# An opening without bias products, self-attention in halves of heads, and left-over query rows on all partitions

## The chip, the cores and the metric

One Trainium2 chip, eight cores. Each core computes one of the eight batch rows with the same program, and no core waits for another. The metric is the device time in microseconds of the slowest core. Three runs of the kernel before took 332.32, 336.35 and 336.51 us; their median is 336.35.

## What is computed

Four transformer blocks in a row on x (100 rows of width 128 for a batch row), each with a cross-attention to a context of 1444 rows of width 96. All is float32.

```
x = x + attention(x Wq, ctx Wk, ctx Wv) Wo + bo              # 16 heads of 8, no bias on q, k, v
x = x + self64(LN(x)); x = x + cross64(LN(x), ctx); x = x + GEGLU(LN(x))
x = LN(x + self8(x));  x = LN(x + cross8(x, ctx));  x = LN(x + mlp(x))
x = x + self8_causal(LN(x)); x = x + cross8_masked(LN(x), ctx); x = x + mlp(LN(x))
```

The first block's query has no bias; the queries of the third and fourth have one. Softmax subtracts the maximum of each row of scores.

## The kernel before, in words

The program is written out by hand for the engines: TensorE (PE), VectorE (DVE), ScalarE (ACT), GpSimd (POOL) and a DMA queue (SP). Every engine runs its own list in order, and semaphores order the lists among one another.

**Opening.** TensorE runs nine products on zeros (L1295, two instructions each) while the first DMAs fly, then waits for the weights of the first copies of the keys and for the context. `rep_pe` makes the copies of the keys (L415); ScalarE rounds them (L420) and VectorE takes the difference (L424). `cross8_pe` for n = 0 then projects the queries. In `cross_q_pe` two products (L496, L501) first write a bias row, which is zero for this block, and the weights add to it (L497, L504, L505).

**An eight-wide cross-attention** (`cross8_pe`, three times, n = 0, 1, 2). 1600 query rows (16 heads by 100) are scored against 1444 keys only for the maximum of each row: twelve tiles of 128 rows and one left-over tile of 64, each in three pieces of 482, 482 and 480 keys, 39 units in all. TensorE makes a unit (L531, left-over ones L533) in one of three banks, VectorE reduces it to a maximum (L679). The left-over units are the tenth to twelfth in the order. After the units of a group of heads follows a chain of small operations on VectorE (`negated_maxima`, L702 to L714), which writes the negated maxima as a high and a low part, and TensorE turns them (`nm_pe`, L544, L545). Four such chains belong to a cross-attention, one for each group. From then on the scores are made again with the keys on the partitions (L552), ScalarE takes the exponential (L648) and TensorE multiplies by the values (L562), while the units of the later groups go on.

For n = 0 the list `START` puts one more piece of work behind each of the first units: four products for the keys (L446), three copies for the left-over rows (L415, then L420 on ScalarE and L424 on VectorE), and after the ninth to eleventh unit the values (L330). VectorE also rounds two constants there (L682, L683).

**GpSimd** in the opening takes differences for the keys (L378), builds tiles of queries (L660), and prepares the fourth stage (`cross1_pool`): it splits the context in a high and a low part (L1235, L1238), waits for a DMA and splits the second layout of the context (L1240, L1243), then splits the bias rows (L1248 to L1257). It waits for the low parts of the second, third and fourth chain of maxima (`nm_low` 3, 4, 5) before L1238, L1243 and L1251.

**An eight-wide self-attention** (`self8_pe`, n = 1, 2). All 16 heads are scored in four banks, VectorE takes one maximum over all of them (L950), TensorE turns it (L889), VectorE adds it to the queries (L953), the scores are made again (L900), ScalarE takes the exponential in two halves of heads (L935), and the products with the values (L910), the copies (L957) and the turning back (L918) go in the same halves. `warm` puts products nobody reads (L256, two instructions each) between the steps.

## Time and profile before

| what | before |
|---|---|
| median of the runs | 336.35 us |
| profiled execution | 332.61 us |
| its span on the slowest core (core 3) | 330.8 us |
| spans of the eight cores | 325.8 to 330.8 us |
| TensorE busy, weight loads | 94%, 74% |
| VectorE, ScalarE, GpSimd busy | 58%, 50%, 19% |
| chain that ended last | TensorE 73%, VectorE 18%, ScalarE 5%, DMA 3% |

The profiled execution lies 1.8 us above its span, and 3.7 us below the median of the runs. A busy TensorE is not one at its peak; its clock, as granted, is given beside. Idle time of the other engines costs nothing by itself.

### The profile page before, as it was taken

Reading aid. Unit: us, or ns where it says so; the run is one execution under the profiler, and the core shown is the slowest. Engines: PE = TensorE matmul, PEld = TensorE weight load, DVE = VectorE, ACT = ScalarE, POOL = GpSimd, SP = SyncE. Lnnn points to the kernel's source line nnn. Section 1 sums busy time; section 2 is a strip of 40 time slices with the busy share of each in tenths; the row PEclk is TensorE's granted clock in tenths of the full one; section 3 lists DMA queues with packets and bytes.
Section 4 is the critical chain, followed back from the end, with each engine's and each line's share of the span. In section 5 each row is a group of like instructions: output and inputs, shape, how many; then the busy total and the mean of one; then the engine's idle time right before and its main releaser. Section 6 shows DMA issues by size and latency. Waiting matters only on the chain.

```text
span 330.8 us, 7414 instructions; the slowest of 8 cores (325.8 to 330.8 us)
## 1 busy us (share of the span) xinstructions
PE 309.5 (94%) x3003; PEld 245.8 (74%) x3003; DVE 191.8 (58%) x410; ACT 166.2 (50%) x413; POOL 62.7 (19%) x64
## 2 busy tenths in 40 slices
PE   6998999899997999999999889899989999999987
PEld 5466676779885788878787769677778878767676
DVE  3369874527296877876533428976332345887431
ACT  1254877326266867577427123477821211377743
POOL 9046608400300000000006923000000702000000
PEclk9679999999997999999999999999999999999999
DMA  6209980000440000000006970000000682000000
GB/s 146 82 0 203 310 351 4 4 0 2 179 188 0 0 2 1 0 2 1 2 0 240 191 136 13 0 3 2 3 5 0 112 182 46 2 2 0 3 4 6
DMA packets 4565, 20.07 MB, mean 61 GB/s; under 512 B 1877, under 2 KB 2153, under 8 KB 4020
## 3 DMA queue, kind: packets, MB, share of 16 engines
q1 hardware_dynamic: 3392, 18.32, 19.0%
q0 software_dynamic: 832, 1.14, 2.4%
q8 instruction: 24, 0.39, 0.5%
q10 hardware_dynamic: 308, 0.14, 0.2%
q14 instruction: 9, 0.07, 0.1%
HBM read 12.32 MB, written 0.05 MB: 37 GB/s over the span
## 4 chain that ended last, share of the span: by engine, by line
PE 73%; DVE 18%; ACT 5%; DMA 3%; issue 2%; SPq 0%; DVEq 0%; ACTq 0%
DVE mx L679 8%; PE PS L562 8%; PE PS L552 8%; PE PS L1134 8%; PE PS L1116 6%; PE PS L256 6%; PE PS L531 5%; PE PS L1101 5%; PE PS L265 3%; DMA W<-in_w 3%; PE PS L278 2%; PE PS L330 2%; DVE mx L1210 2%; PE PS L868 1%; PE PS L544 1%
## 5 line engine op out<-in xcount | busy, mean ns | idle before, releaser
L679 DVE TENSOR_REDUCE mx<-PS 128x1 f32<-128x482 f32 (+3 forms) x117 | 69.5, 649 | 14.6 <-PE PS L531 14.5
L648 ACT ACTIVATE PT<-PS 128x400 f32<-128x400 f32 x144 | 60.2, 513 | 10.3 <-PE PS L552 9.8
L531 PE MATMUL PS<-Kcat,Qbd 128*128 128x482 f32 (+1 forms) x108 | 48.4, 453 | 0.6 <-DVE mx L679 0.2
L552 PE MATMUL PS<-Qbd,Kcat 128*128 128x400 f32 x144 | 47.1, 376 | 1.6 <-ACT Qbd L640 0.8
L256 PE MATMUL PS<-const 128*128 128x112 f32 x276 | 42.3, 277 | 0.6 <-ACT sK L932 0.6
L256 PEld LDWEIGHTS PS<-const 128*128 128x128 f32 x276 | 38.1, 192 | 2.9 <-issue 1.2
L552 PEld LDWEIGHTS PS<-Qbd,Kcat 128*128 128x128 f32 x144 | 24.8, 181 | 13.4 <-ACT PT L648 8.6
L1210 DVE TENSOR_REDUCE mx<-PS 128x1 f32<-128x482 f32 (+3 forms) x39 | 24.9, 654 | 11.7 <-PE PS L1116 11.7
L1221 DVE TENSOR_TENSOR Pl<-PS,Ph 128x512 fp32r<-128x512 f32 (+4 forms) x39 | 25.8, 662 | 6.5 <-ACT Ph L1177 6.3
L1171 ACT ACTIVATE P<-PS,shift 128x482 f32<-128x482 f32 (+1 forms) x36 | 23.7, 660 | 11.4 <-DVE shift L1217 11.3
L562 PE MATMUL PS<-PT,Vaug 128*32 128x100 f32 (+1 forms) x1152 | 29.1, 251 | 0.0
L1177 ACT ACTIVATE Ph<-PS 128x512 fp32r<-128x512 f32 (+4 forms) x39 | 22.4, 578 | 11.8 <-PE PS L1101 11.5
L562 PEld LDWEIGHTS PS<-PT,Vaug 128*32 128x32 f32 (+1 forms) x1152 | 24.5, 110 | 5.0 <-issue 2.7
L531 PEld LDWEIGHTS PS<-Kcat,Qbd 128*128 128x128 f32 x108 | 21.0, 194 | 6.9 <-DVE mx L679 3.5
L1134 PE MATMUL PS<-Ph,nhl 128*96 128x512 f32 (+1 forms) x72 | 23.5, 407 | 0.0
L1101 PEld LDWEIGHTS PS<-const,P 128*128 128x128 f32 (+1 forms) x144 | 18.1, 141 | 6.0 <-issue 0.7
L1101 PE MATMUL PS<-const,P 128*128 128x128 f32 (+1 forms) x144 | 22.2, 278 | 0.0
L691 DVE RECIPROCAL rec<-PS 128x100 f32<-128x100 f32 (+1 forms) x9 | 8.9, 990 | 22.2 <-PE PS L582 22.2
L1116 PE MATMUL PS<-ch,Qh 128*128 128x482 f32 (+3 forms) x39 | 17.7, 453 | 2.0 <-ACT P L1171 2.0
L297 ACT ACTIVATE sq<-PS 128x100 f32<-128x100 f32 x9 | 2.3, 254 | 33.9 <-PE PS L265 33.9
L365 POOL MEMSET nms<- 100x512 f32 x1 | 0.5, 529 | 85.2 <-DVE y L307 85.2
L1116 PE MATMUL PS<-ch,Ql 128*128 128x482 f32 (+3 forms) x39 | 15.3, 393 | 0.0
(232 smaller groups left out, 498.5 us busy)
## 6 DMA issues: line engine op xcount, KB each, us to landing
Kcat<-kh SPq DMA_DIRECT2D x22, 180.5 KB, 3.8
W<-in_w SPq DMA_DIRECT2D x1, 2944.0 KB, 10.4
wc<-in_w1c SPq DMA_DIRECT2D x1, 2688.0 KB, 17.9
ws<-in_w1s SPq DMA_DIRECT2D x1, 2048.0 KB, 12.2
Kcat<-kl SPq DMA_DIRECT2D x11, 180.5 KB, 3.8
W<-in_w SPq DMA_DIRECT2D x1, 1920.0 KB, 8.8
Kleft<-kh POOLq DMA_DIRECT2D x16, 45.1 KB, 4.6
W<-in_w SPq DMA_DIRECT2D x2, 320.0 KB, 8.5
```

Source lines behind the costliest of these rows:

```text
L256: pe.matmul(PS[:, bank, 0:112], ident, const[:, 0:112], start=True, stop=True, skip_group_check=True)
L531: last = pe.matmul(out, Qbd[:, t // 3, q0:q0 + 128], Kcat[:, t // 3, part], start=True, stop=True)
L552: pe.matmul(PS[0:TC[c], 4 + k % 3, 0:GQ], Kcat[:, g, TO[c]:TO[c] + TC[c]], Qbd[:, g, :], start=True, stop=True).then_inc(sem("st"), 1)
L562: last = pe.matmul(PS[32 * j:32 * j + 32, 7, S * g:S * (g + 1)], Vaug[0:TC[c], c, VE * h:VE * h + 32], PT8[0:TC[c], k % RING, S * j:S * (j ...
L648: act.activation(PT8[0:TC[c], k % RING, :], PS[0:TC[c], 4 + k % 3, 0:GQ], ACT.Exp, scale=S8)\
L679: dve.tensor_reduce(mx8[0:rows8(t), t, k:k + 1], PS[0:rows8(t), i % 3, 0:MC[k]], AX.X, ALU.max)\
L1101: last = pe.transpose(PS[0:TC[c], turn_bank(u), col + 128 * j:col + 128 * j + r], p1_of(4 * g + j)[0:r, TO[c]:TO[c] + TC[c]], ident[0:r, 0:r])
L1116: last = pe.matmul(PS[0:rows1(i), bank1(s), 0:MC[s % 3]], ql[:, q], cc[:, part1(s % 3)], start=(a == 0), stop=(a == 2))
L1134: last = pe.matmul(PS[0:C, 6 + g % 2, 0:width1(g)], n_[0:TC[c], c, :], x_[0:TC[c], u % SPLITS, col:col + width1(g)], start=(c == 0 and a = ...
L1171: act.activation(p1_of(i)[0:r, part1(u % 3)], PS[0:r, bank1(u), 0:MC[u % 3]], ACT.Exp, scale=S64, bias=shift1[0:r, i:i + 1], accum_out=sum ...
L1210: dve.tensor_reduce(mx1[0:r, i, s % 3:s % 3 + 1], PS[0:r, bank1(s), 0:MC[s % 3]], AX.X, ALU.max)\
L1221: last = dve.tensor_tensor(Pl[0:rows, u % SPLITS, lo:hi], PS[0:rows, turn_bank(u), lo:hi], Ph[0:rows, u % SPLITS, lo:hi].bitcast(F32), ALU ...
```

## The change

In the opening, 17 products on zeros are made in place of nine, the two bias products and the wait for the bias rows go, and the two constants are rounded on ScalarE. Six more warming products stand behind the twelfth to fourteenth unit of the first cross-attention. The left-over rows take two units in place of three: the tile of their queries has zeros on both sides, so that two products put the scores of two different quarters of the keys on the upper and the lower 64 partitions of one bank; the maxima of the lower half are then moved up by a product, for which TensorE waits. These two units come before the ninth unit, and both wait for all three copies of the left-over keys. GpSimd splits the bias rows after the second chain of maxima, L1238 follows after the third, and the splits of the second layout after the fourth. In the eight-wide self-attention the maximum, its turning, the addition and the second scores go in halves of heads, in other banks, with four warming products between the two turnings, and four in place of two between the two products with the values.

```diff
@@ -35,6 +35,9 @@
+UNITS8 = UNITS - 1
+KC = [362, 362, 360, 360]
+KO = [0, 362, 724, 1084]
...
@@ -247,7 +251,7 @@
-        WARM_START = 9
+        WARM_START = 17
...
@@ -467,17 +471,17 @@
-        LEFT_UNITS = [3 * (QT - 1) + k for k in range(3)]
-        UNIT_ORDER = list(range(9)) + LEFT_UNITS + list(range(9, 3 * (QT - 1)))
+        LEFT_UNITS = [3 * (QT - 1) + k for k in range(2)]
+        UNIT_ORDER = list(range(8)) + LEFT_UNITS + list(range(8, 3 * (QT - 1)))
+        LEFT_SEEN = UNIT_ORDER.index(LEFT_UNITS[1]) + 1
...
-        END[0] += 3
...
-            return 0 if i < END[0] + AHEAD + 1 else 4 * NT if i == UNITS else (i - END[0] - AHEAD) * NT // 9
+            return 0 if i < END[0] + AHEAD + 1 else 4 * NT if i == UNITS8 else (i - END[0] - AHEAD) * NT // 9
...
@@ -492,17 +496,13 @@
-            if n == 0:
-                pe.matmul(PS[:, 4, 0:S], rowbias("qr0", 5), ind(5, S), start=True, stop=False, skip_group_check=True)
-            pe.matmul(PS[:, 4, 0:S], wcol(n, "qr", 0), src[:, :], start=False, stop=True, skip_group_check=True)\
+            pe.matmul(PS[:, 4, 0:S], wcol(n, "qr", 0), src[:, :], start=(n == 0), stop=True, skip_group_check=True)\
...
-                pe.matmul(PS[:, 3, S:GQ + LEFT], rowbias("qr0", 5), ind(5, GQ + LEFT)[:, S:GQ + LEFT], start=True, stop=False,
-                          skip_group_check=True)
...
-                pe.matmul(PS[:, 3, S * g:S * (g + 1)], wcol(n, "qr", g), src[:, :], start=False, stop=False, skip_group_check=True)
-            pe.matmul(PS[:, 3, GQ:GQ + LEFT], wcol(n, "ql"), src[:, S - LEFT:S], start=False, stop=True, skip_group_check=True)\
+                pe.matmul(PS[:, 3, S * g:S * (g + 1)], wcol(n, "qr", g), src[:, :], start=(n == 0), stop=False, skip_group_check=True)
+            pe.matmul(PS[:, 3, GQ:GQ + LEFT], wcol(n, "ql"), src[:, S - LEFT:S], start=(n == 0), stop=True, skip_group_check=True)\
...
@@ -517,7 +517,7 @@
-                pe.wait_ge(*at("rep_split", 0, 4 + k))
+                pe.wait_ge(*at("rep_split", 0, 6))
...
@@ -530,7 +530,11 @@
-                last = pe.matmul(out, Qleft[:, :], Kleft[:, part], start=True, stop=True)
+                for half in range(2):
+                    pair, at_ = KC[2 * k], KO[2 * k + half]
+                    lo = 64 * (1 - half)
+                    last = pe.matmul(PS[:, i % 3, 0:pair], Qleft[:, lo:lo + 128], Kleft[:, at_:at_ + pair],
+                                     start=(half == 0), stop=(half == 1))
...
@@ -591,8 +595,15 @@
+                if i == LEFT_SEEN:
+                    pe.wait_ge(*at("left_max", n, 1))
+                    pe.wait_ge(*at("qr_split", n, 2))
+                    pe.matmul(PS[0:64, 3, 508:509], ident[64:128, 64:128], nmboth[64:128, :], start=True, stop=True,
+                              skip_group_check=True).then_inc(sem("left_moved"), 1)
...
+                if n == 0 and len(START) <= i < END[0] + AHEAD:
+                    warm(pe, 6, 2)
...
@@ -627,6 +638,10 @@
+            if n == 0:
+                act.wait_ge(sem("const_in"), 16)
+                act.activation(identR[:, :], ident, ACT.Copy).then_inc(sem("turners"), 1)
+                act.activation(left16R[:, :], left16, ACT.Copy).then_inc(sem("turners"), 1)
...
@@ -670,19 +685,21 @@
-            dve.tensor_tensor(Qleft[:, :].rearrange("p (g e) -> p g e", g=4),
+            dve.wait_ge(sem("left_padded"), 1)
+            dve.tensor_tensor(Qleft[:, 64:128].rearrange("p (g e) -> p g e", g=4),
...
-                dve.tensor_reduce(mx8[0:rows8(t), t, k:k + 1], PS[0:rows8(t), i % 3, 0:MC[k]], AX.X, ALU.max)\
+                cols = MC[k] if t < QT - 1 else KC[2 * k]
+                dve.tensor_reduce(mx8[:, t, k:k + 1], PS[:, i % 3, 0:cols], AX.X, ALU.max)\
...
-                if n == 0 and i == 0:
-                    dve.tensor_copy(identR[:, :], ident).then_inc(sem("turners"), 1)
-                    dve.tensor_copy(left16R[:, :], left16).then_inc(sem("turners"), 1)
...
+                if i + 1 == LEFT_SEEN:
+                    dve.wait_ge(*at("max_read", n, LEFT_SEEN))
+                    dve.tensor_reduce(nmboth[:, :], mx8[:, QT - 1, 0:2], AX.X, ALU.max, negate=True).then_inc(sem("left_max"), 1)
...
@@ -698,8 +715,10 @@
-            for r, t in parts:
-                dve.tensor_reduce(nm8[r, t], mx8[r, t, :], AX.X, ALU.max, negate=True).then_inc(sem("nm_max"), 1)
+            dve.tensor_reduce(nm8[:, 3 * g:3 * g + 3], mx8[:, 3 * g:3 * g + 3, :], AX.X, ALU.max, negate=True).then_inc(sem("nm_max"), 1)
+            if g == 0:
+                dve.wait_ge(*at("left_moved", n, 1))
+                dve.tensor_tensor(nm8[0:64, QT - 1:QT], nmboth[0:64, :], PS[0:64, 3, 508:509], ALU.min).then_inc(sem("nm_max"), 1)
...
@@ -845,7 +864,9 @@
-        PV8 = (KB8, VB8)
+        TURN8 = (QB8, VB8)
+        PV8 = (4, 5)
+        BACK8, OT8, FILL8 = 3, 4, 7
...
@@ -855,10 +876,11 @@
-        def causal8(pe, m, turned):
+        def causal8(pe, bank, turned, half=None):
...
-            pe.matmul(four(PS[0:S, 4 + m, 0:GQ]), lhsT[:, :], rhs[:, :].unsqueeze(1).broadcast_to([S, 4, S]),
+            lo, count = (0, 4) if half is None else (2 * half, 2)
+            pe.matmul(four(PS[0:S, bank, S * lo:S * (lo + count)]), lhsT[:, :], rhs[:, :].unsqueeze(1).broadcast_to([S, count, S]),
...
@@ -872,7 +894,7 @@
-                    causal8(pe, m, False)
+                    causal8(pe, 4 + m, False)
...
@@ -883,25 +905,33 @@
-            warm(pe, NB8, 6)
-            pe.wait_ge(*at("s8_max", k, 1))
-            for i in range(4):
-                last = pe.transpose(PS[:, QB8, S * i:S * (i + 1)], nms[:, i, :], ident[0:S, 0:S])
-            last.then_inc(sem("s8_turned"), 1)
+            warm(pe, NB8, 4)
+            pe.wait_ge(*at("s8_vc", k, 1))
+            for a in range(2):
+                pe.wait_ge(*at("s8_max", k, a + 1))
+                for i in (2 * a, 2 * a + 1):
+                    last = pe.transpose(PS[:, TURN8[a], S * i:S * (i + 1)], nms[:, i, :], ident[0:S, 0:S])
+                last.then_inc(sem("s8_turned"), 1)
+                if a == 0:
+                    warm(pe, NB8, 4)
...
-                    causal8(pe, m, True)
+                    causal8(pe, 4 + m, True, 0)
+                for m in (1, 3):
+                    causal8(pe, m, True, 1)
...
-            pe.wait_ge(*at("s8_shifted", k, 1))
-            for i in range(4):
-                for m in range(4):
-                    r = slice(32 * m, 32 * m + 9)
-                    last = pe.matmul(PS[0:S, 4 + m, S * i:S * (i + 1)], sK[r, i, :], sQ[r, i, :], start=(n < 2), stop=True,
-                                     skip_group_check=True)
-            last.then_inc(sem("s8_scores"), 1)
-            warm(pe, NB8, 3)
-            pe.wait_ge(*at("s8_vc", k, 1))
+            for a in range(2):
+                pe.wait_ge(*at("s8_shifted", k, a + 1))
+                if n == 2 and a:
+                    for m in (0, 2):
+                        causal8(pe, m, True, 1)
+                for i in (2 * a, 2 * a + 1):
+                    for m in range(4):
+                        r = slice(32 * m, 32 * m + 9)
+                        last = pe.matmul(PS[0:S, 4 * (1 - a) + m, S * i:S * (i + 1)], sK[r, i, :], sQ[r, i, :], start=(n < 2), stop=True,
+                                         skip_group_check=True)
+                last.then_inc(sem("s8_scores"), 1)
...
@@ -911,15 +941,15 @@
-                    warm(pe, QB8, 2)
+                    warm(pe, FILL8, 4)
...
-                    last = pe.transpose(PS[0:S, NB8, 128 * i:128 * i + 128], osb[:, S * i:S * (i + 1)], ident)
+                    last = pe.transpose(PS[0:S, BACK8, 128 * i:128 * i + 128], osb[:, S * i:S * (i + 1)], ident)
...
-            warm(pe, QB8, 3)
+            warm(pe, FILL8, 3)
...
-            pe.transpose(PS[:, VB8, 0:S], sO[:, 0:128], ident[0:S, 0:S]).then_inc(sem("s8_oT"), 1)
+            pe.transpose(PS[:, OT8, 0:S], sO[:, 0:128], ident[0:S, 0:S]).then_inc(sem("s8_oT"), 1)
...
@@ -930,9 +960,9 @@
-            act.wait_ge(*at("s8_scores", k, 1))
...
-                act.activation(sPT[:, :, half8(a), :], PS[0:S, 4:8, 2 * S * a:2 * S * a + 2 * S].rearrange("p m (i q) -> p m i q", q=S),
+                act.wait_ge(*at("s8_scores", k, a + 1))
+                act.activation(sPT[:, :, half8(a), :], PS[0:S, 4 - 4 * a:8 - 4 * a, 2 * S * a:2 * S * a + 2 * S].rearrange("p m (i q) -> p m i q", q=S),
...
@@ -947,22 +977,25 @@
-            dve.tensor_reduce(dst, PS[0:S, 4:8, 0:GQ].rearrange("p m (i k) -> p m i k", k=S), AX.X, ALU.max, negate=True)\
-               .then_inc(sem("s8_max"), 1)
-            dve.wait_ge(*at("s8_turned", k, 1))
-            dve.tensor_tensor(sQ[:, 0:4, :], sQ[:, 0:4, :], four(PS[:, QB8, 0:GQ]), ALU.add).then_inc(sem("s8_shifted"), 1)
+            for a in range(2):
+                src = PS[0:S, 4:8, 2 * S * a:2 * S * a + 2 * S].rearrange("p m (i k) -> p m i k", k=S)
+                dve.tensor_reduce(dst[:, :, half8(a)], src, AX.X, ALU.max, negate=True).then_inc(sem("s8_max"), 1)
+            for a in range(2):
+                dve.wait_ge(*at("s8_turned", k, a + 1))
+                dve.tensor_tensor(sQ[:, half8(a), :], sQ[:, half8(a), :], four(PS[:, TURN8[a], 0:GQ])[:, half8(a), :], ALU.add)\
+                   .then_inc(sem("s8_shifted"), 1)
...
-            pv = PS[0:S, NB8, :].rearrange("p (h e) -> p h e", e=32)
+            pv = PS[0:S, BACK8, :].rearrange("p (h e) -> p h e", e=32)
...
-            dve.tensor_copy(sOT[:, 0, :], PS[:, VB8, 0:S]).then_inc(sem("s8_oTc"), 1)
+            dve.tensor_copy(sOT[:, 0, :], PS[:, OT8, 0:S]).then_inc(sem("s8_oTc"), 1)
...
@@ -1233,20 +1266,12 @@
-            pool.wait_ge(*at("nm_low", 0, 3))
-            pool.wait_ge(*at("ctx_split", 0, 1))
-            pool.tensor_tensor(cl[0:C, :], ctxT[0:C, :], ch[0:C, :].bitcast(F32), ALU.subtract).then_inc(sem("ctx_split"), 1)
-            pool.wait_ge(*at("cn_in", 0, 16))
-            pool.tensor_copy(nh, cn_raw[:, :, :]).then_inc(sem("cn_split"), 1)
-            pool.wait_ge(*at("nm_low", 0, 4))
-            pool.wait_ge(*at("cn_split", 0, 1))
-            pool.tensor_tensor(nl, cn_raw[:, :, :], nh.bitcast(F32), ALU.subtract).then_inc(sem("cn_split"), 1)
...
-            pool.wait_ge(*at("cn_split", 0, 2))
+            pool.wait_ge(*at("nm_low", 0, 3))
+            pool.wait_ge(*at("ctx_split", 0, 1))
...
-            pool.wait_ge(*at("nm_low", 0, 5))
...
@@ -1256,6 +1281,15 @@
+            pool.wait_ge(*at("nm_low", 0, 4))
+            pool.tensor_tensor(cl[0:C, :], ctxT[0:C, :], ch[0:C, :].bitcast(F32), ALU.subtract).then_inc(sem("ctx_split"), 1)
+            pool.wait_ge(*at("cn_in", 0, 16))
+            pool.wait_ge(*at("ctx_split", 0, 2))
+            pool.wait_ge(*at("nm_low", 0, 5))
+            pool.tensor_copy(nh, cn_raw[:, :, :]).then_inc(sem("cn_split"), 1)
+            pool.wait_ge(*at("cn_split", 0, 1))
+            pool.tensor_tensor(nl, cn_raw[:, :, :], nh.bitcast(F32), ALU.subtract).then_inc(sem("cn_split"), 1)
+            pool.wait_ge(*at("cn_split", 0, 2))
...
@@ -1297,8 +1331,8 @@
-            for name, count in (("w0q_in", 16), ("x_in", 16), ("rowb_in", 32)):
-                pe.wait_ge(sem(name), count)
+            for name in ("w0q_in", "x_in"):
+                pe.wait_ge(sem(name), 16)
...
@@ -1401,6 +1435,7 @@
+            dve.memset(Qleft[:, :].bitcast(F32), 0.0).then_inc(sem("left_padded"), 1)
...
```

## Rows read from the trace of the kernel before

**Rows 1.** spans of cores: us from first to last instruction, mean granted clock.
```profile
core 1: 329.6 us, clock 0.984
...
core 3: 330.8 us, clock 0.979
```

**Rows 2.** profile page, 40 slices of core 3: granted clock in tenths.
```profile
PEclk9679999999997999999999999999999999999999
```

**Rows 3.** order of time, L307 first time, cores 6, 0, 1, 3: start, length, engine, line.
```profile
62.44 0.27 DVE L307 TENSOR_SCALAR y<-xn,bias 128x100 f32<-128x100 f32 x1
...
65.26 0.27 DVE L307 TENSOR_SCALAR y<-xn,bias 128x100 f32<-128x100 f32 x1
...
67.45 0.27 DVE L307 TENSOR_SCALAR y<-xn,bias 128x100 f32<-128x100 f32 x1
...
67.59 0.27 DVE L307 TENSOR_SCALAR y<-xn,bias 128x100 f32<-128x100 f32 x1
```

**Rows 4.** order of time, opening of core 3, TensorE; in brackets idle time before.
```profile
4.43 1.90 PE L1295 MATMUL PS<-osb 128*128 128x228 f32 x9
...
8.38 1.02 PE L415 MATMUL PS<-ctxT,W 97*96 97x482 f32 x2 [2.05 <-DMA ctxT<-in_ctxT]
```

**Rows 5.** order of time, opening of core 0, TensorE.
```profile
7.29 1.78 PE L415 MATMUL PS<-ctxT,W 97*96 97x482 f32 x4
...
9.01 0.46 PE L496 MATMUL PS<-rowb 5*128 5x100 f32 x2
...
9.40 0.47 PE L497 MATMUL PS<-x,W 128*128 128x100 f32 x2
...
10.60 0.79 PE L501 MATMUL PS<-rowb 5*128 5x316 f32 x2
...
11.32 0.91 PE L504 MATMUL PS<-x,W 128*128 128x100 f32 x6
```

**Rows 6.** order of time, opening of core 6, TensorE.
```profile
10.58 0.47 PE L497 MATMUL PS<-x,W 128*128 128x100 f32 x2
```

**Rows 7.** order of time, core 0, first left units, TensorE.
```profile
18.47 0.97 PE L531 MATMUL PS<-Kcat,Qbd 128*128 128x482 f32 x2
...
22.60 0.73 PE L531 MATMUL PS<-Kcat,Qbd 128*128 128x482 f32 x2
...
24.58 0.45 PE L544 MATMUL PS<-identR,nmrow 128*98 128x128 f32 x3 [0.59 <-DVE nm L711]
```

**Rows 8.** order of time, core 0, last key split, VectorE.
```profile
19.82 0.70 DVE L424 SCALAR_TENSOR_TENSOR Kleft<-Kleft,bias,PS 96x480 fp32r<-96x480 f32 x1
```

**Rows 9.** order of time, core 0, casts of second to fourth chain of maxima, VectorE.
```profile
29.77 0.17 DVE L707 CAST nmrow<-nm 128x3 fp32r<-128x3 f32 x1
...
37.57 0.17 DVE L707 CAST nmrow<-nm 128x3 fp32r<-128x3 f32 x1
...
45.39 1.91 DVE L707 CAST nmrow<-nm 128x3 fp32r<-128x3 f32 x1
```

**Rows 10.** order of time, core 0, splits and copies on GpSimd.
```profile
30.22 3.28 POOL L1238 TENSOR_TENSOR cl<-ctxT,ch 96x1444 fp32r<-96x1444 f32 x1 [1.74 <-DVE nmrow L711]
...
44.64 2.63 POOL L1243 TENSOR_TENSOR nhl<-cn_raw,nhl 128x1152 fp32r<-128x1152 f32 x1
...
53.32 1.35 POOL L1257 CAST rowr<-rowb 5x1408 fp32r<-5x1408 f32 x1
```

**Rows 11.** stretch of core 0: length, busy of PE, PEld, DVE, ACT, POOL, clock.
```profile
48.00:50.00 2.00, 2.00 (x21) 1.32 (x24) 0.00 (x0) 1.36 (x4) 1.85 (x2) 0.50 0.00 0
```

**Rows 12.** order of time, core 3, second cross-attention, VectorE.
```profile
205.68 2.92 DVE L679 TENSOR_REDUCE mx<-PS 128x1 f32<-128x482 f32 x5 [0.32 <-PE PS L531]
```

**Rows 13.** order of time, core 3, self-attention of eight-wide heads, TensorE.
```profile
185.32 1.59 PE L256 MATMUL PS<-const 128*128 128x112 f32 x12
...
191.68 0.55 PE L910 MATMUL PS<-sPT,sV 100*32 100x100 f32 x16
```

**Rows 14.** order of time, core 3, same stretch, VectorE.
```profile
185.45 1.82 DVE L950 TENSOR_REDUCE nms<-PS 100x16 f32<-100x1600 f32 x1 [1.87 <-PE PS L883]
```

More of the change, by code:

```diff
@@ L100, in build @@
         Qbd = sb("Qbd", [128, 4, GQ], F32R)
-        Qleft = sb("Qleft", [128, 4 * LEFT], F32R)
+        Qleft = sb("Qleft", [128, 12 * LEFT], F32R)
         qh = sb("qh", [128, GQ + LEFT], F32R)
@@ L104, in build @@
         mx8 = sb("mx8", [128, QT, 3])
+        nmboth = sb("nmboth", [128, 1])
         nm8, nm2 = sb("nm8", [128, QT]), sb("nm2", [128, 2], F32R)
@@ L196, in build @@
             kproj=4, kh_done=4, kl_done=4, vproj=3, v_copied=4, ones_k=2, ones_v=1,
-            qr_full=2, qr_high=2, qr_split=2, qbd_first=2, qbd_last=3, smax=UNITS, max_read=UNITS, nm_max=5, nm_high=5, nm_low=5, nm_left=1, nmT=4,
+            qr_full=2, qr_high=2, qr_split=2, qbd_first=2, qbd_last=3, smax=UNITS8, max_read=UNITS8, left_max=1, left_moved=1, nm_max=5, nm_high=5, nm_low=5, nm_left=1, nmT=4,
             nm_split=4, st=4 * NT, exp8=4 * NT, pv8=4 * NT, pv_copied=4, sums8=3, rec8=3, on8=3,
@@ L200, in build @@
             self_turned=4, self_pt=4, self_pv=1, self_rec=1, self_norm=1, self_oT=1, self_oTc=2,
-            s8_q=1, s8_k=1, s8_v=1, s8_qc=1, s8_kc=1, s8_vc=1, s8_ones=1, s8_seen=1, s8_max=1, s8_turned=1, s8_shifted=1,
-            s8_scores=1, s8_exp=2, s8_pv=2, s8_pvc=2, s8_back=1, s8_rec=1, s8_norm=1, s8_oT=1, s8_oTc=1,
+            s8_q=1, s8_k=1, s8_v=1, s8_qc=1, s8_kc=1, s8_vc=1, s8_ones=1, s8_seen=1, s8_max=2, s8_turned=2, s8_shifted=2,
+            s8_scores=2, s8_exp=2, s8_pv=2, s8_pvc=2, s8_back=1, s8_rec=1, s8_norm=1, s8_oT=1, s8_oTc=1,
             ln_sq=1, ln_v=1, ln_std=1, ln_rec=1, ln_mul=1, y_ready=1)
```

## The prediction

> **What bounds the kernel now.** I read the spans of the cores first, since the slowest core alone is timed, then the granted clock, then the opening in order of time on several cores, then the stretches that the change touches. Core 3 ends at 330.8 us and core 1 at 329.6 [rows 1]. The page gives TensorE 73% of the chain that ended last, so what counts is when TensorE starts, where it waits, and its clock. That clock is granted at 2.4 GHz except in a few stretches: on core 3 in two slices of the opening and in the thirteenth, at 99 to 107 us [rows 2]. The lower level is 0.50, 1.2 GHz [rows 11].
>
> Where cores differ is seen at the first normalised tile, L307: 62.44 us on core 6, 65.26 on core 0, 67.45 and 67.59 on cores 1 and 3 [rows 3]. There are two causes.
> - On core 3 the products on zeros ended at 6.3 us and TensorE stood idle for 2.05 us until the context had landed [rows 4]; the half clock of rows 2 comes behind that. Core 6 had no such stretch and is 5.15 us ahead at L307.
> - On core 0 TensorE went from those products into the copies of the keys without idling [rows 5]. But the cast of its fourth chain of maxima took 1.91 us where the others take 0.17 [rows 9], while the subtraction on GpSimd ran from 44.64 to 47.27 [rows 10]. TensorE waited for it, and its clock was at 0.50 from 48 to 50 us [rows 11]. From query projection to L307 core 6 took 62.44 - 10.58 = 51.86 us [rows 3, 6]. Core 0 started at 9.40 [rows 5] and would be at 61.3; it is 4.0 us late.
>
> From L307 to the end core 1 takes 262.15 us, core 3 263.2 with the stretch in the thirteenth slice [rows 1, 3]. So I price one half-clock stretch there at 1.05 us.
>
> **The change, part by part.** The sum is for a core whose data come early, as on core 0, since that core pays for every product added.
>
> *Opening.* Nine instructions on zeros take 1.90 us at full clock, the last one's tail included [rows 4], so 0.19 to 0.21 each. Eight more products are 16 instructions, 3.1 us. On core 0 all of it delays the copies. The first bias product goes: 9.40 - 9.01 = 0.39 us [rows 5]. The query projection moves from 9.40 to 12.1. On core 3 the products would end at 9.4 in place of 6.3, the copies (9.01 - 7.29 = 1.72 us on core 0 [rows 5]) at 11.1: no idle stretch is left there, and I take its half clock as gone. The second bias product saves 11.32 - 10.60 = 0.72 us [rows 5]. The wait for the bias rows costs nothing either way: on a late core the query weights land last.
>
> *Two left units, first cross-attention.* Both now wait for all three copies of the left keys. The last is split on VectorE at 19.82 to 20.52 [rows 8], behind the seventh unit's maximum. TensorE makes the eighth and ninth unit from 18.47 [rows 7] and would reach a left unit at about 19.1, so it stands for 1.4 us, and the products for the values stand behind it. The six warming products are 12 instructions; twelve took 1.59 us [rows 13], 1.4 without the tail. They stand ahead of the turning products. With 0.1 for the product that moves the lower maxima this makes 2.9 us. Against it stands what TensorE idled: between the unit at 22.60 and the turning at 24.58 [rows 7] lie three units of about a quarter of a microsecond, so 1.2 us are free. Net 1.7 us later; the ends are 0 (all of it beside the chain of maxima) and 2.9. Nearest the rows is 1.7. VectorE's shorter maxima gain nothing here, as TensorE is the later one.
>
> *L307 afterwards:* 12.1 + 51.86 - 0.72 + 1.7 = 64.9 us on an early core, 63.9 on one like core 3.
>
> *GpSimd's order.* The split that met the cast now waits for the fourth chain. The 4.0 us of core 0 go, and are already left out, since the base is core 6. What is late next: the splits of the context would end soon after 50 us and are needed some 35 us later. No DMA is moved past another on SP or GpSimd.
>
> *Two left units, second and third cross-attention.* Five maxima take 2.92 us [rows 12], 0.57 apart. The maximum over 1600 elements takes 1.82 us [rows 14], about 1.1 ns an element, so 362 in place of 482 columns make 0.44. Three times 0.57 become two times 0.44, plus a small reduction (small operations take 0.17 [rows 9]) and its wait, 0.35: 0.48 us less. VectorE ends the waits there. Twice: 0.95. Ends: 0, where TensorE's new wait for that reduction is what counts, and 1.7 without its cost. The unit queued behind that wait is needed only after VectorE's next maximum.
>
> *Self-attention in halves.* The maxima take as long as before in sum; turning, addition and second scores of one half go beside the other. By halves of their lengths the first exponential starts about 0.5 us earlier. But the second product with the values, at 191.68 [rows 13], already waited for two warming products, and there are now four: by rows 13 two more products are four instructions, 0.45 us. That leaves 0.05. In the causal one six mask products of half width stand ahead of the first half in place of four, and two more between the halves; I put 0.15 us on top. Sum of both: 0.1 us later. Ends: 1.0 earlier (the halves gain all they can) and 0.6 later.
>
> *At nothing:* the two constants rounded on ScalarE (it waits for TensorE's first keys; without that cover two small operations, such as take 0.17 us on VectorE [rows 9]), and the zeros of the query tile on VectorE, which waits for the first copies.
>
> **Sum.** 64.9 + 262.15 - 0.95 + 0.1 = 326.2 us. The slowest of eight cores catches stretches at half clock; I take two, 2.1 us: 328.3. The profiled execution took 332.61 us for a span of 330.8, so 1.8 lie around it: **330.1 us**. That is 2.5 below the profiled execution, and 1.9% below the median of 336.35. What can be told from no change is about 2%, that is 329.6 us downwards and 343.1 upwards.
>
> **Rivals.**
> - *The opening costs less than I say*, 27%. If the idle time before the turning takes up stall and warming (0 for the 1.7) and the halves gain their 1.0, the sum is 327.3; with one stretch at half clock fewer 326.3. For it: VectorE ends the waits around 24 us. Against: the warming products stand ahead of the turning in TensorE's own list. Own range 326 to 329: faster.
> - *The half clock of the opening comes back*, 17%. The new stall of 1.4 us comes behind an opening that is otherwise dense, and on core 3 an idle 2.05 us was enough. At core 3's price of 5.15 us in place of one of 1.05 the time is 334.2: no difference.
> - *It lasts longer and makes the kernel slower*, 6%. Same place, the stall ahead of the first left unit. Half clock costs half its length where TensorE bounds. Beyond some 14 us of it the time passes 336.4, beyond 27 us 343: slower. For it: on core 3 TensorE stayed at half clock though it was busy. Against: core 3's ended within rows 2's two slices.
> - *GpSimd meets the third chain instead*, 5%. The casts of the second and third chain are 37.57 - 29.77 = 7.80 us apart [rows 9]. GpSimd starts 0.45 us behind the first, at 30.22 [rows 10], and the bias work took 54.67 - 47.27 = 7.4 us [rows 10]. It would end at 37.5, just ahead of the cast at 37.57. From an overlap on it decides, on every core, at up to core 0's 4.0 us: 334.1. The Trainium skill, page "SBUF — State Buffer", section "SBUF: two separate sides", says that VectorE and GpSimd share a pair of ports as an exclusive lock, held for a whole instruction, so that the other blocks fully. Rows 9 and 10 agree: the cast ended at 47.30, with the subtraction at 47.27. By that rule alone only the rest of the copy would be waited for here, and the sum would stay at 330.1.
>
> **How the numbers follow.** My forecast has 45%, with a range of its own from 328.6 to 331.6, about a quarter of it below 329.6. Faster: 27% and 12% of mine, 39%. Slower by over 2%: most of the 6%, 5%. Within 2%: 56%. The range of 326.5 to 334.8 leaves out the best of the first rival and all of the third, and holds the second and the fourth.
>
> **What would show it.** Right: no idle stretch and no half clock ahead of the copies on any core; L307 between 63.5 and 65.5 on all eight; the fourth cast back at 0.17 us; TensorE idle by 1 us or more ahead of the first left unit, on VectorE's split of the last copy; two maxima of 0.52 us where three of 0.65 stood; the second product with the values directly behind warming products. Wrong: L307 above 67 on some core, a long cast in the third chain, or the turning products waiting for VectorE by as much as before.

## The result and the profile after

The changed kernel takes **328.7 us** (median of 4 runs, 328.41 to 328.98) against 336.06 for the kernel before beside it; the ratio is 0.9889, with an interval of 0.9854 to 0.9925. So it is faster by 1.1%, more than the measurement is uncertain and less than the 2% that I asked for. All ratios here compare fast runs alone (neither die longer at a lower clock, and within 1.5% of the kernel's fastest run), so this one is not the quotient of the two medians, 0.978, and one run of a kernel below, at 349.88 us, counts in no ratio. The forecast was 330.1 us.

The profiled run took 328.83 us for a span of 327.0. Two cores of eight lost some of the clock, where [rows 1] has 0.979 and 0.984. The spans (us, mean granted clock):

```profile
core 2: 326.6 us, clock 0.995
...
core 4: 327.0 us, clock 1.000
...
core 6: 326.8 us, clock 0.995
```

The granted clock of the slowest core, 4, in 40 slices. The dips of [rows 2] are gone:

```profile
PEclk9999999999999999999999999999999999999999
```

The opening of core 4 on TensorE, in order of time (start, length, engine, line, operands; in brackets the idle time before and what ended it):

```profile
4.75 5.92 PE L1329 MATMUL PS<-osb 128*128 128x228 f32 x25
10.51 1.78 PE L419 MATMUL PS<-ctxT,W 97*96 97x482 f32 x4
12.13 0.36 PE L499 MATMUL PS<-x,W 128*128 128x100 f32 x2
...
14.58 0.46 PE L531 MATMUL PS<-Kcat,Qbd 128*128 128x482 f32 x1 [0.48 <-issue]
...
22.98 0.57 PE L536 MATMUL PS<-Kleft,Qleft 128*128 128x362 f32 x2 [1.55 <-DVE Kleft L428]
...
28.56 0.59 PE L260 MATMUL PS<-const 128*128 128x112 f32 x4
28.92 0.47 PE L548 MATMUL PS<-identR,nmrow 128*98 128x128 f32 x3
```

The zeros (L1329) run into the copies of the keys (L419) without the gap of [rows 4]. The query projection (L499) stands at 12.13. TensorE waits 1.55 us for VectorE's split (L428) ahead of the first left unit (L536), and the turning (L548) stands directly behind warming products (L260).

The fourth chain of maxima on core 4, first VectorE, then GpSimd. The cast of 1.91 us in [rows 9] is 0.17, and GpSimd begins the splits that it met [rows 10] behind it:

```profile
49.77 0.17 DVE L726 CAST nmrow<-nm 128x3 fp32r<-128x3 f32 x1
```

```profile
50.30 1.15 POOL L1289 CAST nhl<-cn_raw 128x1152 fp32r<-128x1152 f32 x1 [4.46 <-DVE nmrow L730]
51.53 2.67 POOL L1291 TENSOR_TENSOR nhl<-cn_raw,nhl 128x1152 fp32r<-128x1152 f32 x1
```

The first tile (now L311) on core 6, the earliest, and core 1. Where [rows 3] spreads over 5.15 us, all eight cores now lie between 64.42 and 65.89:

```profile
64.42 0.27 DVE L311 TENSOR_SCALAR y<-xn,bias 128x100 f32<-128x100 f32 x1
...
65.88 0.27 DVE L311 TENSOR_SCALAR y<-xn,bias 128x100 f32<-128x100 f32 x1
```

The early cores of before were at 62.4 and are later now, so the work itself did not get shorter up to here. What went are the mishaps of the slow cores: stretches at half clock (0.50, 1.2 GHz) and the long cast. The experiments ask which part of the change removed which.

### The profile page after: what moved, and what is told of

Same layout as the page of the kernel before. It is cut to its first block, busy times and chain, and to the rows that moved or that the text cites. A ratio compares the mean times of both kernels' runs of the same rounds, so it can differ in the third digit from the quotient of the medians.

```text
span 327.0 us, 7493 instructions; the slowest of 8 cores (325.7 to 327.0 us)
## 1 busy us (share of the span) xinstructions
PE 306.4 (94%) x3040; PEld 247.7 (76%) x3040; DVE 188.0 (57%) x413; ACT 166.4 (51%) x415; POOL 62.8 (19%) x64
## 4 chain that ended last, share of the span: by engine, by line
PE 78%; DVE 15%; ACT 5%; issue 2%; DVEq 0%; ACTq 0%
PE PS L566 8%; PE PS L556 8%; PE PS L1167 8%; PE PS L260 8%; DVE mx L696 7%; PE PS L531 6%; PE PS L1149 5%; PE PS L1134 5%; PE PS L269 3%; PE PS L1329 3%; PE PS L334 2%; PE PS L282 2%; DVE mx L1243 2%; PE PS L548 1%; PE PS L890 1%
## 5 line engine op out<-in xcount | busy, mean ns | idle before, releaser
L696 DVE TENSOR_REDUCE mx<-PS 128x1 f32<-128x482 f32 (+2 forms) x114 | 67.7, 644 | 15.2 <-PE PS L531 14.1
L531 PE MATMUL PS<-Kcat,Qbd 128*128 128x482 f32 (+1 forms) x108 | 46.6, 437 | 0.5 <-issue 0.5
L260 PE MATMUL PS<-const 128*128 128x112 f32 x288 | 43.9, 278 | 0.6 <-ACT sK L962 0.6
L260 PEld LDWEIGHTS PS<-const 128*128 128x128 f32 x288 | 39.4, 192 | 2.7 <-issue 1.2
L1243 DVE TENSOR_REDUCE mx<-PS 128x1 f32<-128x482 f32 (+3 forms) x39 | 24.9, 655 | 10.6 <-PE PS L1149 10.6
L531 PEld LDWEIGHTS PS<-Kcat,Qbd 128*128 128x128 f32 x108 | 20.2, 189 | 4.4 <-issue 1.9
L1149 PE MATMUL PS<-cl,Qh 128*128 128x482 f32 (+3 forms) x39 | 14.8, 381 | 0.0
## 6 DMA issues: line engine op xcount, KB each, us to landing
ws<-in_w1s SPq DMA_DIRECT2D x1, 2048.0 KB, 11.7
```

Of the source, the lines that this page charges most:

```text
L260: pe.matmul(PS[:, bank, 0:112], ident, const[:, 0:112], start=True, stop=True, skip_group_check=True)
L531: last = pe.matmul(out, Qbd[:, t // 3, q0:q0 + 128], Kcat[:, t // 3, part], start=True, stop=True)
L696: dve.tensor_reduce(mx8[:, t, k:k + 1], PS[:, i % 3, 0:cols], AX.X, ALU.max)\
L1149: last = pe.matmul(PS[0:rows1(i), bank1(s), 0:MC[s % 3]], ql[:, q], cc[:, part1(s % 3)], start=(a == 0), stop=(a == 2))
L1243: dve.tensor_reduce(mx1[0:r, i, s % 3:s % 3 + 1], PS[0:r, bank1(s), 0:MC[s % 3]], AX.X, ALU.max)\
```

## Experiments: which part removes which mishap

Each ratio is against runs of the kernel before on the same chip in the same session, which scatter more than those of the changed kernel: their medians over all runs were 334.48, 331.63 and 333.06 us in the three sessions.

**GpSimd's order put back.**

```
             pool.wait_ge(*at("ctx_split", 0, 1))
-            pool.tensor_copy(rowt[32:37, 0:wide], rowb[32:37, names]).then_inc(sem("bias_split"), 1)
+            pool.tensor_tensor(cl[0:C, :], ctxT[0:C, :], ch[0:C, :].bitcast(F32), ALU.subtract).then_inc(sem("ctx_split"), 1)
...
```

> The changed kernel with GpSimd's order of before: the two splits of the context ahead of the split of the bias rows. Theory (the order removed the collision): on one core at least a cast or a subtraction of the fourth chain of maxima takes over 1 us while GpSimd subtracts, TensorE waits for it, and the first tile there is later by 1 us, or by up to 4.5 where the half clock follows around 50 us; time 330 to 333. Rival (the casts come 2 us later than before in any case and no longer meet GpSimd): all fourth casts 0.17, no half clock around 50 us, time 328.7.

332.25 us, ratio 0.9994 (0.9963 to 1.0026): the whole gain is gone. The collision came on all eight cores, where before three had it: six casts of 2.19 to 2.51 us, one of 0.84, and a subtraction of 2.51. Core 3, VectorE, GpSimd, and the stretch behind it (length, busy time of PE, PEld, DVE, ACT, POOL, then the granted clock):

```profile
49.71 2.51 DVE L726 CAST nmrow<-nm 128x3 fp32r<-128x3 f32 x1
```

```profile
49.58 2.61 POOL L1276 TENSOR_TENSOR nhl<-cn_raw,nhl 128x1152 fp32r<-128x1152 f32 x1
```

```profile
54.00:56.00 2.00, 2.00 (x43) 1.71 (x34) 0.00 (x0) 1.14 (x4) 2.00 (x1) 0.58 0.00 0
```

The cast ends at 52.22, the subtraction at 52.19. TensorE waits 2.3 us more, then runs at half clock, which costs another 1.0: the first tile is at 68.83, 56.75 us behind the query projection where core 4 of the changed kernel takes 53.44. The Trainium skill, page "SBUF — State Buffer", section "SBUF: two separate sides", calls the port pair of the two engines an exclusive lock that is kept for the whole instruction; these rows agree, 2.51 us for a cast that takes 0.17 alone.

**GpSimd's new order alone, in the kernel before:** the same lines the other way round.

> The kernel before with one part of the change alone: GpSimd's new order. Theory (that order is the whole gain, and the half clock of the opening comes or stays away by chance): all fourth casts 0.17 us and no half clock around 48 us on any core; first tiles 62.4 to 63.5 where the opening has no half clock, 67.5 where it has; the time is then 62.4 to 63.5 + 262.2 + 1.8, and 1.4 more with a stretch near 98 us: 327 to 328.9. Rival (the longer chain of zeros is needed too): a half clock from about 11 us on at least one core, its first tile at 67.5, time 331.5.

331.67 us, ratio 1.0004 (0.9966 to 1.0043): nothing, and the rival was right in time and clock. All casts are 0.17, but three cores fell to half clock at 11.7 to 12.8 us, two near 27. The first tiles of the three are at 64.35 to 65.85, not at 67.5; in the profiled run the slowest core was another one, with a mishap told in the last section. On core 6 TensorE had not idled ahead of the copies; it waited 0.49 us for the bias rows:

```profile
9.02 0.43 PE L496 MATMUL PS<-rowb 5*128 5x100 f32 x2 [0.49 <-DMA rowb<-in_rowb]
```

```profile
12.00:14.00 2.00, 2.00 (x9) 1.66 (x8) 0.58 (x2) 0.43 (x1) 0.00 (x0) 0.50 0.00 0
```

So the order is necessary in the changed kernel and not enough by itself. Two candidates are left for the opening, and each was put on top of it.

**The same with seventeen products on zeros**, the bias products kept.

```
-        WARM_START = 9
+        WARM_START = 17
```

> The kernel before with GpSimd's new order and seventeen products on zeros, its bias passes and left units as they were. Theory (the longer chain of zeros covers the wait for the context, and that keeps the half clock out of the opening): no half clock between 9 and 25 us on any core, first tiles 64.0 to 65.6, time 65.6 + 262.2 + 1.8 = 329.6, or 331 with a stretch near 99 us on the slowest core. Rival (the length of the chain does not decide): a half clock that begins between 9 and 15 us on two or three cores, as with GpSimd's order alone, first tiles up to 68, time 331 to 333.

330.48 us, ratio 0.9971 (0.9943 to 1.0000). No half clock between 9 and 25 us, as the theory said; but cores 0 to 3 and 6 have one at 28.0 to 29.6, and cores 0 to 3 another near 99. Core 2:

```profile
30.00:32.00 2.00, 2.00 (x7) 1.78 (x7) 1.51 (x3) 1.60 (x4) 0.70 (x1) 0.52 0.92 344
```

**The same without the bias products** and the wait for their rows, nine on zeros.

```
-            if n == 0:
-                pe.matmul(PS[:, 4, 0:S], rowbias("qr0", 5), ind(5, S), start=True, stop=False, skip_group_check=True)
-            pe.matmul(PS[:, 4, 0:S], wcol(n, "qr", 0), src[:, :], start=False, stop=True, skip_group_check=True)\
+            pe.matmul(PS[:, 4, 0:S], wcol(n, "qr", 0), src[:, :], start=(n == 0), stop=True, skip_group_check=True)\
...
```

> The kernel before with GpSimd's new order and without the two bias products and the wait for their rows; nine products on zeros. Theory (without those products and that wait the copies and the query projection run densely enough, as in the changed kernel with nine zeros): no half clock between 9 and 25 us, first tiles 61 to 63, time 327 to 328.5. Rival (they have no part in it): a half clock that begins between 9 and 15 us on two or three cores, time 330 to 332.

327.89 us, ratio 0.9875 (0.9833 to 0.9917): in time, with GpSimd's order this is all that the whole change brings. First tiles lie between 59.92 and 62.73 us. TensorE idles ahead of the copies as on the slow cores of before [rows 4], and keeps its clock in the opening. Core 2:

```profile
8.42 1.02 PE L415 MATMUL PS<-ctxT,W 97*96 97x482 f32 x2 [2.02 <-DMA ctxT<-in_ctxT]
```

```profile
12.00:16.00 4.00, 3.95 (x19) 2.72 (x17) 3.97 (x10) 3.09 (x8) 1.44 (x2) 1.00 0.00 0
```

**The changed kernel with nine products on zeros.**

```
-        WARM_START = 17
+        WARM_START = 9
```

> The changed kernel with nine products on zeros at the start in place of seventeen. Theory (the longer chain is what keeps the clock up until the late data land): on early cores the query projection comes 3.1 us earlier, at about 9.0, and the first tile at about 62.4; on the cores where the context lands after 8 us TensorE idles by some 2 us and runs at clock 0.50 for some 10 us from about 11 on, which puts their first tile at 63.5 + 5.15 = 68.6 and the time at 68.6 + 261.3 + 1.8 = 331.7. Rival (the denser copies without bias products are enough): no half clock ahead of the copies, first tile at 63.5 at most, time about 326.6.

327.65 us, ratio 0.9863 (0.9819 to 0.9907): the rival. No core fell to half clock in the opening, and first tiles are at 61.85 to 63.81. Core 7, TensorE:

```profile
3.61 3.99 PE L1329 MATMUL PS<-osb 128*128 128x228 f32 x12
8.70 1.83 PE L419 MATMUL PS<-ctxT,W 97*96 97x482 f32 x4 [1.10 <-DMA ctxT<-in_ctxT]
```

The eight added products cost about 1 us of the time, and once the bias products are gone they protect little: of all cores without bias products and with nine zeros one fell in the opening (in "Mended together" below, behind 1.92 us of idling). The time falls by less than the first tile, since five cores caught the stretch near 98 us here.

Over all profiles: with bias products and nine zeros 5 cores of 16 fell to half clock at 10.9 to 12.8 us, all of them among the eight that had waited 0.33 us or more ahead of the first bias product. With seventeen zeros none of 56 did, and without bias products, with nine, one of 32 (at 9.3 us). The wait alone does not do it: of those 32 cores eight waited 0.33 to 0.85 us ahead of the query projection, which stands there in the product's place, and none of them fell. Nor does the product alone: of the eight cores of the 16 that did not wait none fell. What it is about the two together stays open.

## Experiments: what the parts cost

**Without the twelve warming instructions** ahead of the first turning.

```
-                if n == 0 and len(START) <= i < END[0] + AHEAD:
-                    warm(pe, 6, 2)
```

> The changed kernel without the twelve warming instructions that stand ahead of the first turning of maxima. Theory (they stand in TensorE's list ahead of the turning and only delay it): the first unit to the first turning falls from 14.34 to about 13.3 us, as VectorE's chain then ends the wait; all first tiles 1.0 us earlier, time 327.7. Rival (they keep the clock): a stretch at 0.50 begins between 25 and 30 us on one core or more, the first tile there is no earlier than in the changed kernel, time 328.7 to 331.

First unit to first turning falls from 14.34 to 13.34 us, and the first tiles by 1.0, as the theory had it; no half clock near 25 to 30. On core 6 the turning now follows three units without a gap:

```profile
26.97 0.93 PE L531 MATMUL PS<-Kcat,Qbd 128*128 128x482 f32 x3
28.00 0.45 PE L548 MATMUL PS<-identR,nmrow 128*98 128x128 f32 x3
```

Yet the time is 328.93 us, ratio 0.9905 (0.9874 to 0.9936). Two cores caught the stretch near 99 us and ended at 327.2 and 327.0; the six others ended at 324.3 to 325.2. Core 6:

```profile
99.00:101.00 2.00, 2.00 (x8) 1.69 (x9) 0.66 (x1) 1.14 (x4) 0.00 (x0) 0.50 0.00 0
```

**Left units wait for what they read.**

```
-                pe.wait_ge(*at("rep_split", 0, 6))
+                pe.wait_ge(*at("rep_split", 0, 5 + k))
```

> The changed kernel, in which the first left unit waits for the two copies of the left keys that it reads (columns 0 to 723) and the second for all three, in place of all three for both. Theory (that wait is the 1.5 us that TensorE stands ahead of the first left unit, with the products for the values behind it): the first left unit comes about 1.3 us earlier, VectorE's chain of the first group ends 0.8 to 1.0 earlier, the first turning and the first tile come 0.8 to 1.0 us earlier, time 327.8. Rival (the wait only moves to the second left unit, and the copies of the values on ScalarE set TensorE's pace): first turning at most 0.3 us earlier, time 328.5 to 328.7.

The stall ahead of the first left unit falls from 1.55 to 0.36 us, the first turning comes 1.2 us earlier (13.14 behind the first unit). Core 0, TensorE:

```profile
20.61 0.57 PE L536 MATMUL PS<-Kleft,Qleft 128*128 128x362 f32 x2 [0.36 <-DVE Kleft L428]
```

The time is 328.67 us, ratio 0.9896 (0.9838 to 0.9953): cores 2 and 5 had the stretch near 99 us and ended at 326.7 and 326.9, the rest at 324.8 or less. The mechanism is as expected, and the expected time missed, for the same reason as above.

**The idle stretch near 99 us filled.**

```
+                if s == 12:
+                    pe.wait_ge(*at("exp1", 0, 5))
+                    warm(pe, 4, 8)
```

> The changed kernel with eight warming products in the 2.0 us in which TensorE waits ahead of the thirteenth unit of the cross-attention with two-part operands (97.8 to 99.8 us on core 4); they wait only for an exponential that is done by then. Theory (that idle stretch is what the half clock near 99 us follows on some cores): no stretch at 0.50 between 95 and 106 us on any core, first tile to end 260.8 to 261.5 us on all eight; the time falls little, since the slowest cores of the changed kernel had no such stretch: 328.2 to 328.7. Rival (it comes from something else): the stretch is there on one to four cores with 1.4 us each.

328.55 us, ratio 0.9899 (0.9852 to 0.9946), and the clock is 1.000 on all eight cores in all four runs. Core 2 of the changed kernel, the thirteenth unit of that cross-attention and the stretch behind it:

```profile
98.76 0.46 PE L1149 MATMUL PS<-ch,Qh 128*128 128x482 f32 x1 [2.02 <-ACT P L1204]
```

```profile
99.80:103.00 3.20, 3.20 (x13) 2.64 (x12) 1.82 (x3) 2.09 (x6) 0.00 (x0) 0.55 0.00 0
```

The same core with the products:

```profile
96.51 1.93 PE L260 MATMUL PS<-const 128*128 128x112 f32 x16
98.69 0.46 PE L1152 MATMUL PS<-ch,Qh 128*128 128x482 f32 x1 [0.24 <-ACT P L1207]
```

```profile
99.80:103.00 3.20, 2.86 (x19) 2.28 (x18) 2.69 (x7) 1.94 (x7) 0.00 (x0) 1.00 0.00 0
```

The unit starts no later: 34.23 us behind the first tile (64.53 and 64.46) in both. Over all profiles, 34 cores of 80 had the stretch without these products, none of 32 with them. The idling does not always bring it: core 4 of the changed kernel idles the same 2.02 us and keeps its clock. Where the stretch falls it costs over 1 us: from the second to the third normalised tile core 4 of the changed kernel takes 86.86 us, core 2 87.95 and core 6 88.06; without the twelve instructions it is 86.85 on core 0 and 88.10 on core 3.

**One warming product in place of four between the two products with the values.**

```
-                    warm(pe, FILL8, 4)
+                    warm(pe, FILL8, 1)
```

> The changed kernel with one warming product in place of four between the two products with the values in the self-attention in halves. Theory (the four hold the second product: its exponentials end at 187.47 and it starts at 188.35, directly behind the eighth warming instruction): the second product starts about 0.7 us earlier in both blocks, 1.3 us in all, time 327.4. Rival (the step behind is bound elsewhere, or the half clock begins in the thinner stretch): less than 0.3 us in all, or a stretch at 0.50 within 20 us of it; time 328.4 to 330.

The halves gain what they had lost: from the third to the fourth normalised tile 21.10 us (core 4: 172.28 to 193.38) in place of 21.76, and 16.36 in place of 17.02 in the causal one. But in the profiled run the clock fell there on one core, which takes back 0.95 us. Core 1:

```profile
187.35 0.47 PE L260 MATMUL PS<-const 128*128 128x112 f32 x2
187.76 0.55 PE L940 MATMUL PS<-sPT,sV 100*32 100x100 f32 x16
```

```profile
190.00:192.00 2.00, 2.00 (x10) 1.83 (x10) 0.34 (x2) 0.00 (x0) 0.00 (x0) 0.50 0.89 133
```

328.83 us, ratio 0.9916 (0.9885 to 0.9948): both were right, each for some cores, and the slowest core decides. In the other six runs two to four cores have a mean clock of 0.984 to 0.990; where they lost it was not traced.

**Mended together.** All five edits (nine zeros, no twelve, needed waits, one warming product, filled stretch):

> The changed kernel with nine products on zeros, without the twelve warming instructions ahead of the first turning, with the waits of the left units cut to the copies that each reads, one warming product between the products with the values, and eight in the idle stretch ahead of the thirteenth unit. Theory (the gains add up): slowest first tile 63.8 - 2.0 = 61.8, from there to the end 261.0 - 1.3 = 259.7, no half clock, time 323.3. Rival (the warming was what kept the clock up, so a half clock of the opening or of the first turning comes back): a first tile above 64 on some core, time 326 to 330.

323.10, 324.25 and 325.84 us, ratio 0.9775 (0.9698 to 0.9851). The sum held in the first of these. In the profiled run, the last, core 5 fell to half clock in the opening and near 187 us, cores 1 and 6 near 184, core 1 again near 263. So the next kernel has the four warming products again, and the one after it two, with thirteen zeros:

> The changed kernel with nine products on zeros, without the twelve warming instructions, with the waits of the left units cut to what each reads and the idle stretch ahead of the thirteenth unit filled; four warming products between the products with the values, as in the changed kernel. Theory (those four keep the clock near 185 us, the rest gains as before): no half clock behind 100 us, slowest first tile 61.8, time 61.8 + 261.0 + 1.8 = 324.6, with little scatter. Rival (a half clock of the opening comes back on some core, or the one near 185 us): 326 or more.

```
-        WARM_START = 17
+        WARM_START = 13
...
-                    warm(pe, FILL8, 4)
+                    warm(pe, FILL8, 2)
```

> As the other one, with thirteen products on zeros and two warming products between the products with the values. Theory: first tile 0.8 us later than with nine, 62.6; the second products with the values 0.45 earlier in both blocks, no half clock: 62.6 + 260.1 + 1.8 = 324.5. Rival (two warming products are too few): a half clock near 185 us on two or more cores, 1.0 us each, time 325.5 or more.

324.46 us, ratio 0.9802 (0.9750 to 0.9855), and **324.21 us** (324.16 to 324.44), ratio 0.9796 (0.9744 to 0.9849). Both expectations held; both kernels beat the one before and the changed one, though the intervals leave open whether they beat the one before by 2%. With thirteen zeros and two warming products no core fell:

```profile
core 2: 322.4 us, clock 1.000
core 3: 322.6 us, clock 1.000
```

## Why the prediction was right in its time, and where it missed

On core 4 the sum and the trace compare so: 330.1 + 0.67 (first tile) + 0.16 (from there to the end) - 2.10 (half clock) = 328.83 us. The time lies in the forecast's own range, 328.6 to 331.6, near its lower end, and also in the range of the first rival. The misses partly cancelled.

- **Zeros and first bias product: right.** 12.13 us was measured for 12.1. So close a hit is partly luck: the query projection of the eight cores starts between 10.98 and 12.44.
- **Second bias product: mis-sized.** I took its 0.72 us as gained. From query projection to first unit core 0 of before took 2.84 us and core 4 now takes 2.45, so 0.39. TensorE idles 0.48 us ahead of the first unit: next late is the chain over ScalarE's copies and VectorE that builds the query tile, which the removed product had covered.
- **Left units in the first cross-attention: the stall right, the net a little low.** 1.55 us of idling for 1.4, on the split named. Net 2.0 (14.34 against 12.34 us) for 1.7: VectorE's chain itself came 1.0 us later, since its maxima now wait for TensorE, so less of the 1.2 us was free. The two runs without the warming and with the shorter wait gave back 1.0 and 1.2. Together with the bias product this makes the first tile 0.67 us later than forecast, and the rival of a cheap opening falls.
- **First tiles of 63.5 to 65.5 on all eight:** they lie between 64.42 and 65.89, so the spread was right and the level 0.4 low.
- **GpSimd's order: right, with luck in the third chain.** The fourth cast is 0.17, and with the old order the collision was back, on every core. The rival on the third chain has a slip: 30.22 + 7.4 is 37.62, not 37.5, and so just behind the cast at 37.57. On core 4 the bias work now ends at 41.98 and the third cast starts at 41.97; on the eight cores the end lies between 0.01 us ahead of the start and 0.03 behind it. No third cast is longer than 0.17, but no room was left:

```profile
40.63 1.35 POOL L1282 CAST rowr<-rowb 5x1408 fp32r<-5x1408 f32 x1
```

```profile
41.97 0.17 DVE L726 CAST nmrow<-nm 128x3 fp32r<-128x3 f32 x1
```

- **The half clock of the opening: gone, as forecast, but not for the reason given.** I laid it to the 2.05 us of idling on core 3, which the longer chain would cover. Idling of 2.02 us without bias products left the clock alone; 0.49 us ahead of a bias product did not. The longer chain does cover it, but so does taking the bias products out, and the change does both.
- **Left units later on:** 48.12 us in place of 48.72 from the fourth to the fifth tile (core 4 against core 1 of before), 48.13 in place of 48.64 from the eighth to the ninth. That is 1.11 us for the forecast 0.95. A second effect was not forecast: with the later stages as before, 8 cores of 32 have a stretch at half clock there, at 204 to 213 or 284 to 289 us, which costs about 1.05 (49.76 us from the fourth to the fifth tile on core 0 of before against 48.72 on core 1); with the new ones none of 80. Which edit keeps it away was not tested.
- **Halves of heads:** 0.16 us gained for 0.1 lost. The second product stood directly behind the warming products, as forecast: they end the wait at 188.35 us, the exponentials had ended at 187.47. Core 4:

```profile
187.28 1.15 PE L260 MATMUL PS<-const 128*128 128x112 f32 x8
188.35 0.55 PE L940 MATMUL PS<-sPT,sV 100*32 100x100 f32 x16
```

- **From the last tile to the end,** which I left as it was, core 4 took 6.14 us and core 1 of before 5.56. This, the left units later on and the halves together make the 0.16.
- **Two stretches of half clock on the slowest core: the step that failed most,** 2.1 us. It had none. Cores 2 and 6 had one each, of 1.09 and 1.20 us where I put 1.05, but had first tiles over a microsecond earlier and so tied with the others. A mishap shows in the time only on a core that it makes the latest.

I had set the sum against the profiled 332.61 us. The median of before lies higher, and in the profiled run its cores lose time in five places: in the opening, near 26 us, in the fourth chain, near 99 us and, on three cores, near 209 or 286 us. The slowest of eight draws from all of them. That is also why the parts don't add up: GpSimd's order alone brings nothing (1.0004), all the rest without it brings nothing (0.9994), and together with the missing bias products alone it brings the whole (0.9875).

## What to carry to other kernels

Where the slowest of eight cores is timed, list the mishaps with their place, price and how many cores they hit; removing one shows nothing while another sets the maximum, so remove them together and judge each by the trace, not by the time. A warming product is free only where TensorE would idle: sixteen instructions in an idle 2.0 us cost nothing and made every core even, twelve in a busy list cost 1.0 us. Between the two products with the values four cost 0.66 us a block more than one, but with one the clock fell on some cores. A wait should name what the instruction reads: one that waited for a third copy it did not touch cost 1.2 us.

## What the runs showed of the hardware that I had not expected

- The half clock of the opening went with waiting ahead of a product over five rows (5 cores of 8 that waited), hardly with idling as such: without that product none of 8 fell that waited at the same place. Idling ahead of the copies came before a fall on one core of 32 (1.92 us) and left the clock alone on others (2.02 us).
- With GpSimd's new order alone, core 2 stood still for 1.41 us in the midst of products that waited for nothing the profile shows, half clock followed at 49.0 us, and it was the slowest core at 329.1. Its cause stays open:

```profile
46.95 0.68 PE L562 MATMUL PS<-PT,Vaug 128*32 128x100 f32 x18 [1.41 <-issue]
```
